# Reciprocal root in eight operations instead of nine, one epsilon operation, and the last linears in banks of their own

## What was changed

Three Newton steps (nine operations) become one step of third order (five) and one of Newton (three). The mean squares for the RMS norms are scaled so that their epsilon and that of the layernorms are one operation: the factors are moved into ScalarE's scales and the weights. So the root in the loop has 11 operations where it had 13, and it ends at slot 14 and not at slot 16. In the loop GpSimd no longer makes w + bias: TensorE adds w and the broadcast bias into the linear's bank. After the loop, the linears of b, c and d accumulate in ps_h, ps_p and ps_x/ps_z, on top of w + bias, and VectorE and ScalarE read the banks directly.

```diff
-RSQRT_STEPS = ("x", "xyy", "y") * 3
-NORM_SLOTS = (1, 2, 3, 4, 5, 7, 9, 10, 12, 13, 14, 15, 16)
+RSQRT_STEPS = ("x", "xy", "quadratic", "quadratic_y", "cubic", "x", "xyy", "y")
+NORM_SLOTS = (1, 2, 3, 4, 5, 7, 9, 10, 12, 13, 14)
+    BIAS_FROM = NSEG - 4
+    RMS_FACTOR = (LN_EPS / RMS_EPS) ** 0.5 / D
-        last_banks = (ps_h, ps_x)
+        last_banks = (ps_x, ps_z)
...
         def norm_steps(name):
-            return ["rms"] * (lo < COL_Z) + ["ln"] * (hi > COL_Z) + ["seed"] \
-                + [*RSQRT_STEPS] + ["mean"] * (hi > COL_Z)
+            return ["eps", "seed", *RSQRT_STEPS] + ["mean"] * (hi > COL_Z)
...
+                if step == "xy":
+                    return V.tensor_tensor(t, t, y0, ALU.mult)
+                if step == "quadratic":
+                    return V.scalar_tensor_tensor(out=u, in0=t, scalar=-10.0 / 3.0, in1=y0, op0=ALU.add, op1=ALU.mult)
+                if step == "quadratic_y":
+                    return V.scalar_tensor_tensor(out=t, in0=t, scalar=0.375, in1=u, op0=ALU.mult, op1=ALU.mult)
+                if step == "cubic":
+                    return V.scalar_tensor_tensor(out=y0, in0=y0, scalar=1.875, in1=t, op0=ALU.mult, op1=ALU.add)
...
-            def add_w1b(n, h_done):
-                pe.wait_ge(w1b_ok, n + 1)
+            def add_w_and_bias(n, h_done):
+                pe.wait_ge(w1_ok, n + 1)
                 wait(pe, h_ok, h_done)
                 wait(pe, r_ok, n)
-                add(ps_h, w1b[n % 2], True)
+                add(ps_h, w1[n % 2], True)
+                mm(tok_h, ident[:], bias_b[:].unsqueeze(1).broadcast_to([P, J, D]), start=False, stop=False)
...
             def last_segments(a, b, c, d):       # TensorE
                 down_alone(c)
+                add_w1b_apart(b, ps_h)
                 transpose_y(d)
...
                 last_down(d, 2)
                 last_down(d, 3)
-                linear_alone(b, d + 1)
+                linear_apart(b, ps_h)
                 transpose_xq_apart(c)
-                linear_alone(c, d + 1)
-                last_add_w1b(d)
+                add_w1b_apart(c, ps_p)
+                linear_apart(c, ps_p)
+                last_add_w_and_bias(d)
                 last_transpose_xq(d, 0)
+                last_linear(0)
                 last_transpose_xq(d, 1)
-                last_linear(0)
                 last_linear(1)
...
             def body(s, par, pair_of, has):      # GpSimd
-                if has(-4):
-                    add_bias(s - 4)
...
             def last_segments(a, b, c, d):       # GpSimd
-                last_add_bias(d)
...
             def last_segments(a, b, c, d):       # VectorE
-                add_r(b)
-                moments("r13", r[b % 2], r_ok, b + 1)
+                moments("r13", tok_h, lin_ok, b + 1)
                 last_quantise(d, 0)
                 last_quantise(d, 1)
-                add_r(c)
-                moments("r14", r[c % 2], r_ok, c + 1)
+                moments("r14", tok_p, lin_ok, c + 1)
```

More of the change, by code:

```diff
@@ L111, in build @@
         head_sum = sb("head_sum", [P, 2 * H])
-        sumsq, rs = sb("sumsq", [P, COLS]), sb("rs", [P, COLS])
+        sumsq, rs, cubic = sb("sumsq", [P, COLS]), sb("rs", [P, COLS]), sb("cubic", [P, COLS])
         last_stats, last_moments_of = sb("last_stats", [P, 8, J, 6]), sb("last_moments", [P, 8, J, 2])
@@ L191, in build @@
         newton = scan_bank[:, newton_at:newton_at + COLS]
-        last_banks = (ps_h, ps_x)
+        last_banks = (ps_x, ps_z)
+        tok_p = ps_p[:].rearrange("p (j d) -> p j d", j=J)
         outer_q = outer_bank[:, 0:TOK // 2].bitcast(BF16)
@@ L553, in linear_alone, with add_w1b_apart, linear_apart @@
                 last.then_inc(lin_ok, 1)
+            def add_w1b_apart(n, bank):
+                pe.wait_ge(w1b_ok, n + 1 - BIAS_FROM)
+                if bank is ps_h:
+                    wait(pe, ssh_ok, NSEG)
+                    wait(pe, h_ok, NSEG)
+                    wait(pe, r_ok, n)
+                else:
+                    wait(pe, act_ok, (NSEG - 1) * VC + FC)
+                add(bank, w1b[n % 2], True)
+            def linear_apart(n, bank):
+                pe.wait_ge(xqT_ok, n + 1)
+                for j in range(J):
+                    for i, w in enumerate(w8part):
+                        last = mm(bank[:, j * P:(j + 1) * P], xqT[:, j * P:(j + 1) * P], w[:],
+                                  start=False, stop=(j == J - 1 and i == 2))
+                last.then_inc(lin_ok, 1)
             def down_alone(n):
@@ L577, in last_transpose_xq, with last_add_w_and_bias @@
                 last.then_inc(last_xqtr_ok, 1)
-            def last_add_w1b(n):
-                pe.wait_ge(w1b_ok, n + 1)
-                wait(pe, r_ok, n)
+            def last_add_w_and_bias(n):
                 wait(pe, silu_ok, n * FC + FC)
                 for half in range(2):
-                    mm(half_of(last_banks[half], half), ident[:], half_of(w1b[n % 2][:].rearrange("p j d -> p (j d)"), half),
-                       start=True, stop=False)
+                    pe.wait_ge(last_w_ok, half + 1)
+                    bank = half_of(last_banks[half], half)
+                    mm(bank, ident[:], half_of(w1[n % 2][:].rearrange("p j d -> p (j d)"), half), start=True, stop=False)
+                    mm(bank.rearrange("p (j d) -> p j d", d=D), ident[:],
+                       bias_b[:].unsqueeze(1).broadcast_to([P, J // 2, D]), start=False, stop=False)
             def last_linear(half):
@@ L748, in body @@
                 if has(-4):
-                    add_w1b(s - 4, done(s))
+                    add_w_and_bias(s - 4, done(s))
                     linear(s - 4)
@@ L807, in _ @@
             activation = nc.scalar.activation
-            RMS = float(D) ** -0.5
+            RMS = (LN_EPS / RMS_EPS) ** 0.5
             def tiles(func, dst, src, accum=None, bias_of=None, scale_of=None, scale=1.0):
@@ L870, in scale_w @@
                 sc.wait_ge(norm_ok, normed)
-                wait(sc, w1b_ok, n - 1)
+                wait(sc, lin_ok, n - 1)
                 tiles(ACT.Identity, w1[n % 2], z[n % 2], scale_of=rs_z, bias_of=nmean_rs[:, 0:J]).then_inc(w1_ok, 1)
@@ L939, in last_w @@
             def last_w(n, name, src):
-                wait(sc, w1b_ok, n - 1)
+                wait(sc, lin_ok, min(n - 1, BIAS_FROM))
+                wait(sc, w1b_ok, n - 1 - BIAS_FROM)
                 last_scale(w1[n % 2], src, name).then_inc(w1_ok, 1)
@@ L973, in last_yout_half @@
                 for j in range(J // 2):
-                    last = activation(xh[:, j, :], tok_h[:, j, :], ACT.Identity, scale=last_rs[:, i, j:j + 1],
+                    last = activation(xh[:, j, :], last_banks[0][:, j * P:(j + 1) * P], ACT.Identity, scale=last_rs[:, i, j:j + 1],
                                       bias=last_shift[:, i, j:j + 1])
@@ L1018, in copy_head_sums @@
                 wait(sc, sums_out, n * 32)
-                activation(ssT[P // 2:P, :], ps_x[P // 2:P, :], ACT.Copy).then_inc(ssT_ok, 1)
+                activation(ssT[P // 2:P, :], ps_x[P // 2:P, :], ACT.Copy, scale=float(D) ** 3,
+                           bias=float(D) ** 3 * RMS_EPS - D * LN_EPS).then_inc(ssT_ok, 1)
             def negate_v(n):
@@ L1167, in last_segments @@
                 last_xqT(d, 1)
-                last_yout(b, "r13", r[b % 2])
-                last_yout(c, "r14", r[c % 2])
+                last_yout(b, "r13", tok_h)
+                last_yout(c, "r14", tok_p)
                 last_yout_half(d)
@@ L1224, in add_bias @@
                 pool.wait_ge(w1_ok, n + 1)
-                wait(pool, lin_ok, n)
                 tt(w1b[n % 2][:], w1[n % 2][:], bias_b[:].unsqueeze(1).broadcast_to([P, J, D]), ALU.add).then_inc(w1b_ok, 1)
@@ L1237, in add_bias_apart @@
                 tt(w1b[n % 2][:], w1[n % 2][:], bias_b[:].unsqueeze(1).broadcast_to([P, J, D]), ALU.add).then_inc(w1b_ok, 1)
[L1239 to L1242, removed]
             def body(s, par, pair_of, has):
@@ L1300, in scale_qkv_weights @@
                 for w in (wq, wk, wv, wb):
-                    V.tensor_scalar(w[:], w[:], ln1c[:, 0:1], None, ALU.mult).then_inc(qkv_w_scaled, 1)
+                    V.tensor_scalar(w[:], w[:], ln1c[:, 0:1], RMS_FACTOR, ALU.mult, ALU.mult).then_inc(qkv_w_scaled, 1)
             def scale_weights():
@@ L1305, in scale_weights @@
                 for w in (wg, wu):
-                    V.tensor_scalar(w[:], w[:], ln2c[:, 0:1], None, ALU.mult).then_inc(w_scaled, 1)
+                    V.tensor_scalar(w[:], w[:], ln2c[:, 0:1], RMS_FACTOR, ALU.mult, ALU.mult).then_inc(w_scaled, 1)
                 V.reciprocal(isc_inv[:], isc[:]).then_inc(w_scaled, 1)
@@ L1323, in _, with rsqrt_step @@
             dve.wait_ge(init_ok, 3)
-            def rsqrt_step(step, x0, y0, t):
+            def rsqrt_step(step, x0, y0, t, u):
                 if step == "x":
                     return V.tensor_tensor(t, x0, y0, ALU.mult)
+                if step == "xy":
```

(9 more changed lines are left out.)

## The computation

```python
def rmsnorm(x, w): return x * rsqrt(mean(x * x) + 1e-6) * w
def l2norm(x):     return x * rsqrt(sum(x * x) + 1e-6)
x1 = rmsnorm(x, ln1)
q  = l2norm(silu(x1 @ Wq).reshape(B, S, 16, 8))       # k likewise
v  = silu(x1 @ Wv); beta = sigmoid(x1 @ Wb)
for t in range(S):                                    # delta rule, states 8 x 8 a head
    Sk = einsum(state, k[t])
    state = state + beta[t] * outer(k[t], v[t] - Sk)
    o[t] = einsum(state, q[t])
h = x + o @ Wo
y = rmsnorm(h, ln2)
z = x + h + (silu(y @ Wg) * (y @ Wu)) @ Wd
w = layernorm(z)                                      # eps 1e-5
r = w + quantise_fp8(w / input_scale) @ W8.T + bias
out = layernorm(r)
```

## The kernel as it stood

| | before |
|---|---|
| time, median of 3 | 614.02 us |
| profiled execution, its own time | 612.67 us |
| its span in the profile | 610.9 us |
| VectorE (DVE) busy | 544.3 us, 89% |
| TensorE (PE) busy | 478.5 us, 78% |
| GpSimd (POOL) busy | 460.9 us, 75% |
| ScalarE (ACT) busy | 413.0 us, 68% |
| mean granted TensorE clock | 0.935 of full |

### Profiler output for the unedited kernel

How to read it: one execution, slowest core, us unless ns; L and a number is a source line. 1 busy time by engine, 2 the same in 40 slices (tenths; PEclk the granted TensorE clock), 3 DMA queues, 4 the chain that set the end, 5 groups by cost and what they waited for, 6 DMA issues and landing times.

```text
span 610.9 us, 9022 instructions
## 1 busy us (share of the span) xinstructions
PE 478.5 (78%) x2121; PEld 301.7 (49%) x2121; DVE 544.3 (89%) x1463; ACT 413.0 (68%) x1282; POOL 460.9 (75%) x332
## 2 busy tenths in 40 slices
PE   3553556898898988898888897998888788789862
PEld 1111334464556564555555563656564465547541
DVE  3589999999999999999999998999999899977676
ACT  4661434767487897969697977788795838364473
POOL 1007676877989998989898997999898889865440
PEclk9776687999899999999999998999998989799996
DMA  5756053534435261716253535335260702021012
GB/s 139 151 122 135 1 93 92 89 98 81 106 57 129 51 152 28 161 33 129 58 102 102 97 108 93 111 68 119 51 137 23 152 12 71 1 69 28 10 34 52
DMA packets 205716, 51.07 MB, mean 84 GB/s; under 512 B 163168, under 2 KB 205408, under 8 KB 205664
## 3 DMA queue, kind: packets, MB, share of 16 engines
q1 hardware_dynamic: 205088, 50.24, 38.3%
q10 hardware_dynamic: 576, 0.26, 0.2%
HBM read 27.93 MB, written 22.54 MB: 83 GB/s over the span
## 4 chain that ended last, share of the span: by engine, by line
PE 38%; DVE 25%; POOL 19%; issue 9%; ACT 6%; DMA 0%; POOLq 0%; ACTq 0%; DVEq 0%
PE ps_p L518 15%; POOL qs_prod L301 9%; DVE states L1470 6%; DVE outer_bank L1461 4%; POOL wu_rows L352 4%; POOL solve_tmp L349 4%; DVE ws_prod L1454 4%; PE ps_z L637 4%; DVE scan_bank L1459 3%; PE ps_g L534 3%; PE ps_x L633 2%; PE ps_g L535 2%; PE ps_x L534 2%; PE ps_p L535 2%; PE ps_h L637 2%
## 5 line engine op out<-in xcount | busy, mean ns | idle before, releaser
L518 PE MATMUL ps_p<-qs_prod,ident 128*128 128x256 f32 x496 | 123.6, 406 | 41.2 <-POOL qs_prod L301 39.9
L1470 DVE TENSOR_TENSOR states<-states,outer_bank 128x128 f32<-128x128 f32 x512 | 145.5, 284 | 11.1
L301 POOL TENSOR_TENSOR qs_prod<-states,qn_rows 128x2048 f32<-128x2048 f32 (+1 forms) x32 | 144.6, 4526 | 1.7 <-DVE states L1470 1.4
L518 PEld LDWEIGHTS ps_p<-qs_prod,ident 128*128 128x128 f32 x496 | 99.7, 204 | 74.2 <-POOL qs_prod L301 51.3
L1459 DVE TENSOR_REDUCE scan_bank<-ws_prod 128x64 f32<-128x576 f32 x128 | 97.1, 759 | 3.2
L1454 DVE TENSOR_TENSOR ws_prod<-scan_bank,states 128x512 f32<-128x512 f32 x128 | 88.4, 691 | 5.3 <-DVE scan_bank L1442 0.5
L1461 DVE TENSOR_TENSOR outer_bank<-scan_bank,kb_rows 128x512 f32<-128x512 f32 x128 | 89.0, 695 | 2.4
L352 POOL TENSOR_TENSOR wu_rows<-wu_rows,solve_tmp 128x768 f32<-128x768 f32 (+2 forms) x45 | 57.7, 1281 | 3.5
L668 PE MATMUL ps_z<-wd,act 128*128 128x128 f32 x448 | 53.2, 277 | 3.4 <-DVE act L1430 3.4
L1215 POOL TENSOR_TENSOR act<-pool_gate,pool_up 128x512 f32<-128x512 f32 x30 | 38.2, 1274 | 21.9 <-ACT pool_up L834 16.4
L349 POOL TENSOR_TENSOR solve_tmp<-pair,wu_rows 128x768 f32<-128x768 f32 (+2 forms) x45 | 48.2, 1072 | 7.0 <-DVE pair L1479 4.6
(11 more groups left out here) (197 smaller groups left out, 1140.1 us busy)
## 6 DMA issues: line engine op xcount, KB each, us to landing
d_qkv<-qkvT SPq DMA_DIRECT2D x48, 256.0 KB, 4.6
raw<-d_qkv SPq DMA_DIRECT2D x32, 384.0 KB, 4.0
xr<-in_L_attn_hidden_states SPq DMA_DIRECT2D x64, 64.0 KB, 2.1
d_o<-o_lane SPq DMA_DIRECT2D x16, 256.0 KB, 2.2
oT<-d_o SPq DMA_DIRECT2D x16, 256.0 KB, 3.4
xa<-in_L_attn_hidden_states SPq DMA_DIRECT2D x62, 64.0 KB, 2.7
out<-yout SPq DMA_DIRECT2D x60, 64.0 KB, 2.2
d_stat<-ssT SPq DMA_DIRECT2D x32, 32.0 KB, 1.9
```

Of the source, the lines that this page charges most:

```text
L301: return tensor_tensor(qs_prod[half][:, :, cols].rearrange("p k (t s v) -> p t s v k", s=SL, v=DK), states[:, t0:t0 + count].rearrange("p ...
L518: last = mm(ps_o, ident[:], qs_prod[half][:, k, :], start=(k == 0), stop=(k == DK - 1))
L1470: V.tensor_tensor(states[:, t0 + i, :], states[:, (t0 + i - 1) % T, :], outer[:, i, :], ALU.subtract).then_inc(scan_ok, 1)
```

## A guess before measuring

VectorE sets the pace in the loop, busy 94 of every 100 us. Gains 1.6 (operations) + 5 (earlier root end) + 3 (after the loop) - 0.8 (w1b wait) + 0.5 (prologue, shorter roots) = 9.3 us, so 604.7 us, between 599.5 and 610.

## On the chip

Change in run time: +3.6%.

| | before | after |
|---|---|---|
| time, median | 612.36 us (4 runs, 610.64 to 614.27) | 641.24 us (4 runs, 629.72 to 643.97) |
| profiled execution, its span | 612.67, 610.9 us | 638.87, 636.3 us |
| ratio | | 1.036, 95% interval 1.021 to 1.050 |

The ratio compares fast runs alone and leaves out the two above 643 us, which lie over 1.5% above the fastest and count as slow. By it the kernel became slower by some 3.6%; by the medians of all four runs it is 4.7%. The prediction had been 604.7 us.

What follows compares the result with a forecast made beforehand.

Steps and rivals of the forecast that it cites:

- the earlier end of the root: In the loop: root ends two slots, some 1.7 us, sooner, shortening VectorE's gate waits; 4 us, and 1 us more in the last turn.
- The way to the slower side: In 12 turns TensorE's 0.86 us bias product delays read-out sums and gates: about 10 us added, time 620 us; slower: 0.04.
- The price of an operation in the gaps of the scan: In the loop's scan chunks: each root operation costs only 0.08 us; removing two gives about 0.1 us a turn, 1.6 over 16.
- The gain by waits: In ten loop turns VectorE waits 5.6 us for the gate; TensorE limits the advance to 1 us a turn, so 4 us.
- The end of the kernel: Last turn and after: 1 us from the gate wait, 3 us from TensorE's wait and a slow quantising addition, against 0.8 us.
- The last turn: In the loop's last turn VectorE's wait for the gate is 2.85 us; the earlier root end gains 1 us there.
- as forecast (0.8): After the loop: TensorE waits for w1b of b and adds it ahead of the transposes of d; costs about 0.8 us.
- the prologue and the shorter roots: The prologue and the shorter roots were counted as a gain of 0.5 us.

## Review

### Why the prediction was wrong

**The main cause.** The kernel became slower because one VectorE operation that the change doesn't touch, the integer mask-and-or of the fp8 step (the mask below), went from 0.67 to 3.35 us on average: 50.2 us instead of 10.1 in 15 of them, on the engine that sets the pace. It collides with GpSimd's 4.55 us read-out product, which started 0.57 us behind it before (319.23 against 318.66) and 0.25 us ahead of it after (365.34 against 365.59). The product moved because the shorter root ends two slots sooner and GpSimd starts its next segment 0.29 us behind the start of the root's last operation in both kernels: in a turn the root ended 1.68 us sooner, the product started 1.27 us sooner, and the mask only 0.46 us. With the new root as the only change the kernel took 635.5 us; with the root's last operation held back by two slots in the whole change it took 605.4; with the mask moved four slots ahead, 600.8; with the mask in a form that doesn't wait for GpSimd, at its old slot and with the product still starting before it, 599.1. The old kernel with the mask three slots later, and nothing of the change, took 667.5. The kernel before took 612.7 to 613.7 us beside these runs.

**The step that failed.** The prediction counted the earlier end of the root, "two slots, some 1.7 us, sooner", as a pure gain of 5 us: it followed it through ScalarE and TensorE to the gate for which VectorE waited. It did not follow the same release into GpSimd, and did not ask what a long GpSimd product would meet when it came sooner; it put this at nothing without a reason. What the runs showed in its place is a collision worth 40.1 us of VectorE's time. GpSimd's wait could have been found in the trace of the kernel before, though less plainly than ScalarE's. The row of its first operation on a segment names the root, but by waits from the first three turns; in the eleven turns from 150 to 530 us it stood 16.3 us and the trace names no releaser ("issue"), and only the starts, 0.29 us behind the root's last operation each time, point to it:

```profile
L317 POOL TENSOR_TENSOR wu_rows<-raw,rs 128x512 f32<-128x512 f32 x15 | 21.8, 1452 | 39.9 <-DVE rs L1331 17.4
...
POOL wu_rows L317 <- issue: 16.3, 11, 1.9
```

The warning stood in the rows: after the loop one quantising addition took 1.45 us beside a GpSimd operation and its twin 0.43, and the prediction used it for the end of the kernel alone. In the loop the mask took 0.89 us in eight turns of twelve and 0.42 in the others, just ahead of a product of over 4.5 us. The range went no further than 610 us, because its way to the slower side was another one.

**The way to the slower side.** The prediction feared that TensorE's added bias product, 0.86 us in each of 12 turns, would delay the engines behind it and bring the time to 620 us. With this product and the new banks of the last linears, but the old root, the kernel took 613.8 us, ratio 1.002 (0.9985 to 1.005): it is no cause of the loss. The loop was 2.9 us longer in that trace. Of this 1.8 us are masks of 0.88 us where some had taken 0.42, and 1.0 us are waits of VectorE for ScalarE; whether the product caused these waits stayed open.

**The price of an operation in the gaps of the scan.** The prediction had 0.08 us for each, from three chunks of the scan with 13 of them (11.84 us) against 3.61 us for a chunk without, and counted 0.1 us a turn for the two that go. This was about right: the three chunks with 11 operations took 11.68 us in a turn of the kernel after (339.03 to 350.71), 0.16 us less for two operations less.

**The gain by waits.** It was there, and larger than forecast. The gate is a row of the FFN that ScalarE makes after the root and VectorE then needs. With the mask in the form that doesn't wait, twelve turns of the loop took 383.6 us instead of 392.6, so 8.9 us less, where the prediction had some 5 (4 for the waits, 0.1 a turn for the operations). In these turns 5.6 us of waits for the gate went, all that there were; the two operations give some 1.9 us at 0.16 a turn, and the masks 0.7. In the whole kernel 2.4 us of 10.9 were left of this wait. The prediction counted only 4 of the 5.6 us, because it took TensorE to limit the advance to 1 us a turn; the longest of these waits, 1.9 us, went as well.

**The end of the kernel.** The sum was roughly right, 4.9 us less (83.7 instead of 88.6 us from the first product of the last segment) where the prediction had 3.2, but its parts were not. The last turn, for which it had 1 us, gave most: up to the second-last of the 15 masks the kernel after was 3.3 us shorter, and VectorE's wait of 2.85 us for the gate was gone. The stretch from there to the last of the 15 was 0.7 us longer, as forecast (0.8): TensorE idled 1.12 us for w1b (w plus bias, which GpSimd makes) of the second of the last four segments. What follows, with the last linears in banks of their own and shorter roots, gave 2.3 us and not 3. Ahead of the twelve turns the kernel after was 1.2 us shorter, where the prediction had 0.5 for the prologue and the shorter roots together.

**The sum.** Without the collision the change gives 12 to 15 us (600.8 us with the mask four slots ahead, beside 612.7 before; 599.1 with the other form, beside 613.7), where 9.3 were forecast. The gains that the prediction counted were real and undersized. One side effect that it didn't count, 40.1 us of longer masks, turned the result.

### What to carry to other kernels

When an engine is released sooner, follow the release into every engine that waits for it, and look what its next long instruction will overlap. An instruction whose duration has two values in the trace of the kernel before may be one that waits for another engine though no semaphore says so. Here the view of the mask gives the shortest, the median and the longest of 15, in ns:

```profile
L1371 DVE TENSOR_SCALAR magic<-xs_round x15: 419/885/898, 156.3 to 583.9; 128x512 int32<-128x512 int32 x15
```

Compare its end with the end of the other engine's instruction, and price it by the longest instruction that it could meet, which was over 4.5 us here. A place in the schedule that is right by half a microsecond is made safe by an earlier slot or by a form that doesn't wait, before anything ahead of it is made faster.

### What the runs showed of the hardware

- A TENSOR_SCALAR of 128x512 int32, SBUF to SBUF, took 0.42 us alone on VectorE, and stood until the end of a GpSimd TENSOR_TENSOR in progress: in the kernel after it took 4.16 to 4.70 us behind a product of 4.55 us that had begun 0.13 to 0.66 us before it, and ended 0.27 to 0.29 us behind the product's end each time.
- A SCALAR_TENSOR_TENSOR with its second input in PSUM took 0.68 us in each of 15 cases, and nine of them began inside the same product.
- A TENSOR_TENSOR of 128x256 with both inputs in SBUF waited too. In the kernel before the quantising addition that began at 594.59, 0.10 us behind GpSimd's bias addition of 1.27 us (594.49), took 1.45 us and ended 0.28 us behind it; its twin took 0.43. Without GpSimd's addition both took 0.42 to 0.43 us in the kernel after.
- The order of start decided the case with the smallest distance on record, 0.02 us: with the new root alone the mask that began at 401.88, with the product at 401.90, took 0.42 us, and the product's record rose from 4.56 to 4.82 us.
- The collision did not come in every turn. With the new root alone the turns were 35.5 to 35.9 us with it and 31.7 to 32.1 without, and the runs spread from 626.0 to 636.4 us; the kernel after spread from 629.7 to 644.0. That the spread is the number of collisions is likely from this, but the shortest runs have no trace.
